# A whole-array product of 256 columns behind each early pair of the second attention

### Which function is being tuned?

```python
Q = (hs @ q_w + q_b).reshape(B, S, H, HD).transpose(0, 2, 1, 3)
K = (hs @ k_w + k_b).reshape(B, S, H, KPH).transpose(0, 2, 1, 3)
V = (hs @ v_w + v_b).reshape(B, S, H, KPH).transpose(0, 2, 1, 3)
scores = jnp.einsum('bhsk,bhtk->bhst', Q[..., :KPH], K) / math.sqrt(KPH)
attn = jax.nn.softmax(scores, axis=-1)
ao = jnp.einsum('bhst,bhtv->bhsv', attn, V)
...
mla_out = ao @ o_w + o_b
```

### Which lines change?

Behind each of the 24 early pairs, TensorE multiplies `w_group`, the weights of the projection (128 by 128), with 256 columns of `xT`, into half a bank of `ring`. Nothing reads the result; the scores write the banks anew later. The product waits for no semaphore and signals none.

```diff
@@ second_attention_stage
     SLOTS = 4
     BROUGHT = 16 * HG
+    HALF = BANK // 2
...
+                def fill_array(pair):
+
+                    at = PAD + S + pair % 4 * HALF
+                    nc.tensor.matmul(ring[:, pair % 3, 0:HALF], w_group[:, 0:D], xT[:, at:at + HALF], start=True, stop=True)
+
                 for pair in range(PAIRS + LEAD):
                     largest(pair)
+                    fill_array(pair)
                 for number in range(BLOCKS_ALL):
```

### What does the profiler show before the change?

The page is one execution under the profiler, slowest core; times in us unless marked ns, Lnnn a source line. Parts: engine busy times, 40 slices in busy tenths (PEclk is TensorE's granted clock), DMA queues, the critical chain, the costliest instruction groups (busy, mean ns, idle before and its releaser), DMA issues. The chain is left out here.

```text
span 1671.0 us, 38567 instructions
## 1 busy us (share of the span) xinstructions
PE 1525.5 (91%) x13838; PEld 820.4 (49%) x13838; DVE 1285.2 (77%) x1898; ACT 1298.8 (78%) x2494; POOL 507.2 (30%) x736
## 2 busy tenths in 40 slices
PE   8999999999996999999999999999999996684397
PEld 5555555555552343434434343435777752233386
DVE  5777777777758799999999999984764536887375
ACT  5777777777771799999999999998778858986287
POOL 1222222222236000110010101212889941224476
PEclk9999999999995699999999999999999988897699
DMA  2121123232201201101100111103334410003221
GB/s 85 22 94 56 56 75 130 75 130 75 88 17 41 104 17 27 22 4 28 25 14 12 26 24 32 32 4 60 78 72 102 83 36 0 1 0 146 63 64 34
DMA packets 54413, 85.81 MB, mean 51 GB/s; under 512 B 23744, under 2 KB 29512, under 8 KB 53904
## 3 DMA queue, kind: packets, MB, share of 16 engines
q1 hardware_dynamic: 48912, 77.24, 17.3%
q0 software_dynamic: 5376, 6.96, 1.5%
HBM read 33.24 MB, written 24.44 MB: 35 GB/s over the span
## 5 line engine op out<-in xcount | busy, mean ns | idle before, releaser
L1029 DVE TENSOR_REDUCE m_half_max<-m_pairs 128x2 f32<-128x1024 f32 x512 | 588.6, 1215 | 27.3 <-PE m_pairs L858 27.0
L950 ACT ACTIVATE m_probs<-m_ring 128x512 f32<-128x512 f32 x1024 | 543.2, 597 | 72.3 <-PE m_ring L868 54.6
L316 ACT ACTIVATE a_probs<-a_scores,a_neg_max 128x1024 f32<-128x1024 f32 x256 | 285.4, 1115 | 122.2 <-DVE a_neg_max L328 122.2
L328 DVE TENSOR_REDUCE a_neg_max<-a_scores 128x1 f32<-128x1024 f32 x257 | 310.5, 1215 | 90.1 <-PE a_scores L242 90.1
L884 PE MATMUL m_acc<-m_probs,m_v_aug 128*32 128x256 f32 (+1 forms) x4032 | 332.3, 403 | 0.0
L868 PE MATMUL m_ring<-m_q,m_k 32*128 32x512 f32 x1024 | 323.8, 505 | 6.0 <-DMA m_q<-sorted_results 4.1
L858 PE MATMUL m_pairs<-m_k,m_q 16*128 16x512 f32 x1024 | 267.9, 520 | 14.5 <-DVE m_half_max L1029 10.2
L868 PEld LDWEIGHTS m_ring<-m_q,m_k 32*128 32x128 f32 x1024 | 150.9, 185 | 235.2 <-ACT m_probs L950 146.5
L242 PE MATMUL a_scores<-a_q,a_k_own 64*128 64x512 f32 x516 | 258.4, 617 | 6.0 <-ACT a_probs L316 5.6
L242 PE MATMUL a_scores<-a_q,a_k_other 64*128 64x512 f32 x516 | 256.8, 617 | 1.3 <-ACT a_probs L316 0.8
L374 POOL TENSOR_TENSOR a_scaled<-values,a_inv 128x128 f32<-128x128 f32 x256 | 102.7, 401 | 371.3 <-DVE a_inv L355 240.5
(11 more groups left out here) (309 smaller groups left out, 2037.1 us busy)
## 6 DMA issues: line engine op xcount, KB each, us to landing
sorted_tokens<-a_blank SPq DMA_DIRECT2D x8, 2176.0 KB, 7.3
e_gates<-sorted_results SPq DMA_DIRECT2D x64, 256.0 KB, 9.1
a_k_other<-a_k_own SPq DMA_DIRECT2D x66, 128.0 KB, 2.3
m_k<-m_k_init SPq DMA_DIRECT2D x8, 512.0 KB, 3.8
m_q<-xT SPq DMA_DIRECT2D x8, 512.0 KB, 4.3
f_records<-sorted_tokens SPq DMA_DIRECT2D x40, 68.0 KB, 1.8
e_w<-e_w_dram SPq DMA_DIRECT2D x1, 2064.0 KB, 8.7
xT<-x_t_dram SPq DMA_DIRECT2D x4, 512.0 KB, 6.6
```

Of the source, the lines that this page charges most:

```text
L316: nc.scalar.activation(probs[:, g, :], scores[:, slot(h * G + g), :], ACT.Exp, bias=neg_max[:, g:g + 1], accum_out=total[:, g:g + 1]).then ...
L328: nc.vector.tensor_reduce(neg_max[:, i % G:i % G + 1], scores[:, slot(i), :], AX, ALU.max, negate=True).then_inc(max_done, 1)
L950: nc.scalar.activation(probs[:, u % SLOTS, head, :], ring[:, bank, :], ACT.Exp, scale=0.5).then_inc(ring_taken, 1)
L1029: nc.vector.tensor_reduce(half_max[:, pair // PAIRS % 2, at:at + 2], pairs[:, pair % 2, :, :], AX, ALU.max).then_inc(pair_taken, 1)
```

### What were the times without the change?

| | |
|---|---|
| median of 3 runs | 1690.28 us |
| the three runs | 1672.95, 1690.28, 1694.64 us |
| the profiled execution | 1672.91 us, span 1671.0 us |
| mean granted clock of TensorE | 0.946 |
| TensorE busy (matmul) | 1525.5 us, 91% |
| VectorE busy | 1285.2 us, 77% |
| ScalarE busy | 1298.8 us, 78% |
| second attention in the span | about 505 to 1125 us |

### What was expected?

It took VectorE to pace the early pairs and the queue of stores, spreads and copies, started by the first maxima, to hold block 1. Nothing gained and 0 to 3 us lost; forecast 1689 us, range 1672 to 1699.

### Faster or slower?

New time over old: 1.0102, so slower.

| | before | after |
|---|---|---|
| median of 20 runs | 1672.12 us | 1689.27 us |
| range | 1668.99 to 1694.64 us | 1683.11 to 1709.62 us |
| profiled execution | 1672.91 us, span 1671.0 us | 1688.44 us, span 1686.6 us |
| mean granted clock there | 0.946 | 0.942 |

The ratio after over before is 1.0102, with a 95% interval of 1.0077 to 1.0127: slower by about 17 us. Ratios leave out executions over 1.5% above the fastest one of the same kernel, and in the experiments they can differ from the quotient of the two medians. The median of 1690.28 us that stood ahead of the prediction came from three runs; over 20 runs the kernel before takes 1672.12 us. So the forecast of 1689 us agrees with the measured 1689.27 us only by accident: the forecast's own sum was 0 to 3 us of loss.

What follows compares the result with a forecast made beforehand.

Steps and rivals of the forecast that it cites:

- the forecast's own sum: Whole kernel: nothing gained from an earlier block 0, 0 to 3 us lost by the added products.
- the products lift the clock: Opening's 24 early pairs: added products return TensorE's clock to its upper level after three or four slow pairs, up to 2.6 us.
- The sign that the prediction started from: Clock at 0.93 in 568 to 570 us, just behind the first two products of the whole array.
- the price at either level: Early pairs: pair with product up to 1.8 us at the lower clock; 0.5 + 0.5 us hidden under 1.13 afterwards.
- The rival: Opening: products never lift the clock, 18 pairs each cost 0.66 us, 12 us in all, 1702 us; chance of slower 0.03.
- a faster block 0 gives nothing: Block 0 ends 6 to 7 us earlier, but block 1 can't start earlier; TensorE waits 8 to 9 us, clock falls.

### Why the loss came, and where the prediction was wrong

**The cause.** In the trace the 24 added products never lifted TensorE's clock, and at 1.2 GHz each made its pair 0.74 us longer on TensorE's own path. The stage opens with 24 pairs of 16-row products, which VectorE's reductions paced at 1.13 us a pair, with TensorE idle for 0.34 us in each. With the product the pair takes 1.87 us: from start to start, 0.72 us for the pair and 1.15 for the product, of which 0.41 fills what had been left up to VectorE's 1.13. So a pair costs 0.74 us more: 24 x 0.74 = 17.8 us. Of that, 1.5 us fill a wait for the maxima that block 0 had before. In the traces block 0 starts 16.9 us later (550.73 against 533.81 us) and block 1, which had 2.13 us of waiting to give, 14.7 us later (576.26 against 561.54). The span grew by 15.6 us and the time by 17 us (1.0102, 1.0077 to 1.0127). The start of the projection, which comes early in block 1 (counted from the first pair), set beside the time, for the runs that changed the products:

| products behind the pairs | us a pair | projection later, us | time over before |
|---|---|---|---|
| none (before) | 1.13 | | |
| 64 columns | 1.34 | 2.2 | +0.33% [0.02, 0.63] |
| 256 columns, a quarter of the array | 1.71 | 10.6 | +0.71% [0.44, 0.98] |
| 256 columns (the change) | 1.87 | 14.4 | +1.02% [0.77, 1.27] |
| 512 columns | 2.73 | 34.9 | +2.14% [1.86, 2.41] |

The time follows the length of the products; 1% is 16.7 us. With products behind the last six pairs only, block 1 started at the time of before, and the ratio was 1.0025 [1.0004, 1.0045]. With the same 24 products at the upper clock, behind a burst that had raised it, a pair took 1.13 us again, and the loss was 0.27% [0.03, 0.51], burst included.

**Step that failed: the products lift the clock.** The prediction took the clock's return behind the two projection products to mean that any product of the whole array lifts it, and priced three or four slow pairs, 2.6 us at most. The clock stayed at 0.50 through all 24, and with twice the columns through 64 us in which TensorE had no idle time. The kind of product is not at fault: five with 512 columns back to back, ahead of the same 24 pairs, and the clock went from 0.50 to 1.00 5.7 us after the first of them. The 24 pairs with their products then ran at 1.00 to the last, and the clock was up for 30.7 us. So the mixture held an upper clock, in that run, and could not win one. Why it holds and does not win is not shown; nor did it hold in every case, since with three products ahead of the stage and 1.14 us of idle behind them the clock fell 2.7 us into the same mixture. The sign that the prediction started from, the rise behind the projection, was weaker than it looked: with products behind the last six pairs only the clock rose at 546.8 us, 18 us ahead of the projection, and with products that fill a quarter of the array the first projection, at 574.28 us, left it at 0.50.

The Trainium skill, "TensorE: Matmul & The Clock Gate", Part 1, says that "the default state is throttled, and activity releases the throttle". The burst agrees: 0.50 to 1.00 in 5.7 us. The 64 us at 0.50 in which TensorE was never idle do not fit it, and there the measurement decides.

**Step that was right: the price at either level.** The prediction put a pair with its product at up to 1.8 us at the lower level; it took 1.87, 0.07 more. It put the two at 0.5 + 0.5 us at the upper level, hidden under VectorE's 1.13; behind the burst they took 1.06 to 1.13 us and VectorE did not wait.

**The rival was the outcome, with too few pairs in it.** "The products never lift the clock" was named as the strongest way to a slower kernel, but priced with the 18 pairs ahead of the first maxima at 0.66 us each, 12 us. The maxima were indeed 13.6 us late (turned at 541.47 against 527.90 us). But they were not what block 0 waited for in the end: TensorE had all 24 pairs and their products in its program ahead of the first scores, until 550.7 us, while the maxima's loads were issued at 544.15. The count should have been 24, and the row 1.87 - 1.13 = 0.74, which gives 17.8 us.

**Step that was right: a faster block 0 gives nothing.** The prediction said that block 1 can't start earlier, because the store of its maxima stands in the queue behind eight copies, and that the clock would fall in the wait. The run with products behind the last six pairs shows just that, for the one execution that was traced: the clock was back at 546.8 us, TensorE waited 4.96 us, the clock fell at 560.4 us, and block 1 started at 561.51 us, 0.03 us from before. The wait was shorter than the 8 to 9 us predicted, as the clock was back for only the second part of block 0. So even a clock that came back early had little to give here.

**The level of the forecast.** It started from a median of three runs, 1690.28 us; the kernel before takes 1672.12 us over 20. The forecast of 1689 us even stood 1.3 us below that median, although its own sum was a loss of 0 to 3 us; from 1672.12 us that sum gives at most 1675. The match with 1689.27 us is luck.

**What stays open.** The runs after spread from 1683 to 1710 us, and the longest have the lowest mean clock (0.924 to 0.932 in the five that took over 1703 us). The trace of the kernel whose products fill a quarter of the array, taken in an execution of 1707.16 us, shows how that can look: the clock rose only at 605.7 us, 1.6 us after the second projection began. Whether the change makes this more frequent was not tried. The burst without the 24 products was not run either, so what it would give by itself is not known.

### What carries over to other kernels?

A product that is added to raise TensorE's clock is paid at the lower clock until it works, so price it as if it never does: its full length less the idle time that it fills, times the number of such products that TensorE has queued ahead of the next step that others wait for. Look at what the next stage waits for before buying clock: here a queue of copies pinned block 1, and an early finish of block 0 turned into a wait in which the clock fell. If such products are tried, set them back to back in one burst, look at the granted clock, and count the burst itself, which here took 7.3 us: with it and the 24 products the kernel was still 0.27% [0.03, 0.51] slower than with neither.

### What did the runs show of the hardware?

- The clock can depend on how TensorE got there: the same 24 pairs with 256-column products ran at 0.50 from beginning to end when they began at 0.50, and at 1.00 throughout when five back-to-back products of 512 columns stood ahead of them and the clock had risen. Each is one trace; the mean granted clocks of all runs, 0.924 to 0.950 without the burst and 0.950 to 0.961 with it, agree.
- TensorE without idle time for 64 us, 24 whole-array products of 2.0 us among 16-row pairs, stayed at 1.2 GHz.
- The clock can rise with no whole-array product of this kind near: once it did so at 546.8 us, in the middle of block 0, 10 us after the last one.
- The product's time hangs little on the part of the array: with 32 weight columns instead of 128 it took 0.99 us of the pair instead of 1.15. Nor does it shrink to nothing with its columns: at the lower clock 64 columns took 0.62 us of the pair, 256 took 1.15 and 512 took 2.0.
